# Seven of 391 gathered tiles fetched row by row by SyncE in a graph layer

### What is the reference?

```
weights = einsum('rb,bio->rio', coefficients, bases)      # 16 x 128 x 128
out = x @ w_self.T                                        # 3125 x 128
msg[e] = x[dst[e]] @ weights[type[e]]                     # 50000 x 128
out = out.at[src[e]].add(msg[e])
y = layernorm(x + out)                                    # over 128 features, eps 1e-5
```

### What does the change do?

SyncE (SP) takes over 7 tiles: one of the first set, two of the second, four of the third. They are inserted in the order of tiles at places 72, 121, 170, 219, 268, 317 and 358. For each set, VectorE copies the row numbers of its tiles, TensorE turns them from a column into a row by a matmul with the identity, and VectorE copies them back as integers. SP waits for the whole table, loads eight numbers at a time into registers and issues a DMA for each row, 128 for a tile, into one of two buffers. TensorE takes such a tile from that buffer. GpSimd gathers the other 384 tiles, into 28 buffers instead of 32. The third and fourth sets' sorting is spread over slightly other places.

```diff
+BY_SP = (1, 2, 4, 0)
+SP_AT = (72, 121, 170, 219, 268, 317, 358)
...
-RG = 32
+RG = 28
...
-BEGIN = (None, None, 30, sum(NEW[:2]) + 8)
-SPAN = (None, None, sum(NEW[:2]) - CARRY - RR - 2 - 30, NEW[2] - CARRY - RR - 12)
+BEGIN = (None, None, 30, SET_AT[2] + 20)
+SPAN = (None, None, SET_AT[2] - RR - 2 - BEGIN[2], SET_AT[3] - RR - 4 - BEGIN[3])
...
+            for s in range(RY):
+                sp.wait_ge(y_stored[s], stored(max(q for q in range(NB) if q % RY == s)))
+            for f, n in enumerate(SP_AT):
+                i, t, _ = ORDER[n]
+                no = t - (TILES[i] - BY_SP[i])
+                sp.wait_ge(fetch_ready, i + 1)
+                if f >= 2:
+                    sp.wait_ge(summed, SP_AT[f - 2] + 1)
+                for p in range(0, P, GP):
+                    _, numbers = nc.values_load_multi_w_load_instructions(
+                        fetch_i[no:no + 1, i, p:p + GP], engines=[mybir.EngineType.SP], min_val=0, max_val=NODES * TYPES - 1,
+                        skip_runtime_bounds_check_because="it is the row of a node and a type")
+                    for c, number in enumerate(numbers):
+                        sp.dma_start(fetch[p + c:p + c + 1, f % 2, :], table[bass.ds(number, 1), :]).then_inc(fetched[f % 2], 16)
...
-            for n in range(GATHERS):
+            for g, n in enumerate(GATHER_AT):
...
-                if n >= RG and n % GU == 0:
-                    pool.wait_ge(summed, min(n + GU, GATHERS) - RG)
+                if g >= RG and g % GU == 0:
+                    pool.wait_ge(summed, GATHER_AT[min(g + GU, GATHERS) - RG - 1] + 1)
...
-                nc.vector.scalar_tensor_tensor(sidx[:, i, 0:t], table_hi[:, 0:t], 0.0, table_lo[:, 0:t], ALU.max,
-                                               ALU.add).then_inc(indices_ready, 1)
+                step(nc.vector.scalar_tensor_tensor(sidx[:, i, 0:t], table_hi[:, 0:t], 0.0, table_lo[:, 0:t], ALU.max, ALU.add))
+                dve.sem_inc(indices_ready, 1)
...
+            def want_rows(i):
+                f = BY_SP[i]
+                nc.vector.tensor_copy(fetch_f[:, 0:f], sidx[:, i, TILES[i] - f:TILES[i]]).then_inc(fetch_known, 1)
+
+            def turned_rows(i):
+                f = BY_SP[i]
+                dve.wait_ge(fetch_turned, i + 1)
+                dve.wait_ge(prefix_ready, i + 2)
+                nc.vector.tensor_copy(fetch_i[0:f, i, :], ps[0:f, 7, 384:384 + P]).then_inc(fetch_ready, 1)
...
             for i in range(BATCHED, SETS):
+                want_rows(i - 1)
                 count_blocks(i, one_sum)
                 prefix_at[i] = n - RR + 1
                 one_sum()
+                turned_rows(i - 1)
...
+            def turn_rows(i):
+                pe.wait_ge(fetch_known, i + 1)
+                nc.tensor.matmul(ps[0:BY_SP[i], 7, 384:384 + P], fetch_f[:, 0:BY_SP[i]], ident[:, :], start=True,
+                                 stop=True).then_inc(fetch_turned, 1)
...
-                pe.wait_ge(gathered[n % RG], 16 * (n // RG + 1))
+                if n in SP_AT:
+                    f = SP_AT.index(n)
+                    tile = fetch[:, f % 2, :]
+                    pe.wait_ge(fetched[f % 2], 16 * P * (f // 2 + 1))
+                else:
+                    g = GATHER_AT.index(n)
+                    tile = gath[:, g % RG, :]
+                    pe.wait_ge(gathered[g % RG], 16 * (g // RG + 1))
```

More of the change, by code:

```diff
@@ L58 @@
 SPREAD = 1 << 15
+BY_SP = (1, 2, 4, 0)
+SP_AT = (72, 121, 170, 219, 268, 317, 358)
 STEP = 6
-ORDER = [(i, t, None) for i in range(LAST) for t in range(CARRY, TILES[i])]
-BEFORE_LAST = len(ORDER)
+ORDER = [(i, t, None) for i in range(LAST) for t in range(CARRY, TILES[i] - BY_SP[i])]
 narrow = iter(range(WIDE, TILES[LAST]))
@@ L66 @@
     ORDER += [(LAST, next(narrow), None) for _ in range(STEP)] + [(LAST, w, w)]
-WIDE_DONE = len(ORDER) - BEFORE_LAST
+WIDE_END = len(ORDER) + len(SP_AT)
 ORDER += [(LAST, t, None) for t in narrow]
-GATHERS = len(ORDER)
+for n, tile in zip(SP_AT, [(i, TILES[i] - BY_SP[i] + f, None) for i in range(SETS) for f in range(BY_SP[i])]):
+    ORDER.insert(n, tile)
+TOTAL = len(ORDER)
+BEFORE_LAST = TOTAL - TILES[LAST]
+WIDE_DONE = WIDE_END - BEFORE_LAST
 SET_AT = [next(n for n, o in enumerate(ORDER) if o[0] == i) for i in range(SETS)]
@@ L72 @@
 NARROW_AT = [n for n, (_, _, w) in enumerate(ORDER) if w is None]
-assert GATHERS == sum(NEW)
+GATHER_AT = [n for n in range(TOTAL) if n not in SP_AT]
+GATHERS = len(GATHER_AT)
+assert TOTAL == sum(NEW) and len(SP_AT) == sum(BY_SP) and max(SP_AT) < WIDE_AT[-1]
 PARTIAL = 6
 EARLY = NB - PARTIAL
-RG = 32
+RG = 28
 RR = 12
@@ L220, in rgcn @@
         sq = xT_whole[:, 0:4, :]
+        fetch = sb("fetch", [P, 2, D], F32)
+        fetch_f = sb("fetch_f", [P, max(BY_SP)], F32)
+        fetch_i = sb("fetch_i", [max(BY_SP), SETS, P], I32)
         hsum = sb("hsum", [P, NB], F32)
@@ L277, in rgcn @@
         gathered = [sem(f"gathered{i}") for i in range(RG)]
+        fetched = [sem(f"fetched{i}") for i in range(2)]
+        fetch_known = sem("fetch_known")
+        fetch_turned = sem("fetch_turned")
+        fetch_ready = sem("fetch_ready")
         rowoh_ready = sem("rowoh_ready")
@@ L381, in _, with gather @@
                 pool.dma_start(rows[q * P:(q + 1) * P, :], gath[:, 0:TYPES, :].rearrange("p t o -> p (t o)")).then_inc(filled, 16)
-            def gather(n):
-                i, t, _ = ORDER[n]
+            def gather(g):
+                i, t, _ = ORDER[GATHER_AT[g]]
                 nc.gpsimd.indirect_dma_start(
-                    out=gath[:, n % RG, :], out_offset=None, in_=table[:, :],
+                    out=gath[:, g % RG, :], out_offset=None, in_=table[:, :],
                     in_offset=bass.IndirectOffsetOnAxis(ap=sidx[:, i, t:t + 1], axis=0)
-                ).then_inc(gathered[n % RG], 16)
+                ).then_inc(gathered[g % RG], 16)
             pool.wait_ge(filled, 16 * PARTIAL)
@@ L405, in _ @@
                     nc.gpsimd.nop(nofuse=True)
-                if n >= RG and n % GU == 0:
-                    pool.wait_ge(summed, min(n + GU, GATHERS) - RG)
+                if g >= RG and g % GU == 0:
+                    pool.wait_ge(summed, GATHER_AT[min(g + GU, GATHERS) - RG - 1] + 1)
                     nc.gpsimd.nop(nofuse=True)
-                gather(n)
+                gather(g)
         @block.scalar
@@ L485, in _ @@
                 if bank < XG - 1:
-                    done = act.value_load(ends_i[0:1, 2 * bank + 1:2 * bank + 2], min_val=BEFORE_LAST + WIDE_DONE, max_val=GATHERS)
+                    done = act.value_load(ends_i[0:1, 2 * bank + 1:2 * bank + 2], min_val=BEFORE_LAST + WIDE_DONE, max_val=TOTAL)
                     act.wait_ge(summed, done)
                 else:
-                    act.wait_ge(summed, GATHERS)
+                    act.wait_ge(summed, TOTAL)
                 for q in range(nodes.start, nodes.stop):
@@ L738, in _ @@
             read_words(0)
+            want_rows(0)
             count_blocks(1)
+            turned_rows(0)
             count_down(1)
@@ L773, in _ @@
                 read_words(i)
-            sums(None, GATHERS)
+            sums(None, TOTAL)
             for bank in range(XG):
@@ L891, in _ @@
                 if q == 11:
+                    turn_rows(0)
                     block_prefix(1)
@@ L928, in add_tile @@
                         last = nc.tensor.matmul(acc[:, bass.ds(col + c * P, P)], rowoh[:, m % RR, c * P:(c + 1) * P],
-                                                gath[:, n % RG, :], start=False, stop=False, skip_group_check=True)
+                                                tile, start=False, stop=False, skip_group_check=True)
                 else:
@@ L938, in add_tile @@
                                      skip_group_check=True).then_inc(self_added, 1)
-            for n in range(GATHERS):
+            for n in range(TOTAL):
                 for i in range(BATCHED, SETS):
                     if n == prefix_at[i]:
+                        turn_rows(i - 1)
                         block_prefix(i)
```

### What does the profiler show before the change?

One profiled execution on the slowest core, in us unless ns is written; L12 is line 12 of the kernel. 1 busy time (PEld: TensorE's weight loads), 2 busy tenths in 40 slices (PEclk: granted clock), 3 DMA queues, 4 the chain that ended last, 5 costly groups with the idle time before them and its releaser, 6 DMA issues.

```text
span 608.4 us, 11118 instructions
## 1 busy us (share of the span) xinstructions
PE 484.7 (80%) x3449; PEld 418.1 (69%) x3449; DVE 363.2 (60%) x1336; ACT 331.7 (55%) x776; POOL 396.0 (65%) x417
## 2 busy tenths in 40 slices
PE   7299999766976777766677777866789999999955
PEld 3278888556965656655565666855679999999854
DVE  7579878979986566646877665765322212322351
ACT  2386785300996676620047666763252667666372
POOL 6100004878777777777777777777777777777773
PEclk9689999977989898897779889999758999999976
DMA  7898887611222121221221222221222222222233
GB/s 222 311 398 364 334 366 290 247 49 43 55 52 53 53 53 52 54 53 53 52 53 52 53 53 54 53 53 52 53 55 54 54 53 53 53 53 54 53 92 95
DMA packets 26325, 65.40 MB, mean 107 GB/s; under 512 B 9030, under 2 KB 15024, under 8 KB 22304
## 3 DMA queue, kind: packets, MB, share of 16 engines
q0 software_dynamic: 13376, 31.94, 19.1%
q1 hardware_dynamic: 11226, 30.51, 13.0%
q10 hardware_dynamic: 1670, 2.26, 1.3%
HBM read 29.53 MB, written 35.15 MB: 106 GB/s over the span
## 4 chain that ended last, share of the span: by engine, by line
PE 34%; POOL 31%; DMA 15%; issue 13%; DVE 5%; ACT 1%; POOLq 0%; ACTq 0%; DVEq 0%
POOL gath L385 31%; DMA gath<-table,sidx 11%; PE ps L928 11%; PE ps L932 7%; PE ps L841 4%; PE ps L843 4%; PE ps L842 4%; PE ps L861 2%; DMA ytile<-weights 2%; DVE x_sb L710 1%; DMA bases_sb<-in_bases 1%; DVE rank L566 1%; DMA weights<-ytile 1%; PE ps L798 1%; PE ps L875 1%
## 5 line engine op out<-in xcount | busy, mean ns | idle before, releaser
L385 POOL DMA_INDIRECT gath<-table,sidx x391 | 383.3, 980 | 184.9 <-issue 105.4
L928 PE MATMUL ps<-gath,x_sb 128*128 128x128 f32 x1512 | 272.6, 324 | 80.7 <-DVE x_sb L710 42.3
L928 PEld LDWEIGHTS ps<-gath,x_sb 128*128 128x128 f32 x1512 | 224.7, 221 | 116.6 <-issue 115.9
L710 DVE TENSOR_SCALAR x_sb<-iota_row,srow 128x256 f32<-128x256 f32 x378 | 135.0, 361 | 201.8 <-PE ps L928 195.6
L461 ACT ACTIVATE slotoh<-bases_sb,code_f 128x128 f16<-128x128 f16 x510 | 162.9, 390 | 142.0 <-DVE tileoh L667 140.0
L932 PE MATMUL ps<-gath,ytile 128*128 128x128 f32 x650 | 75.7, 276 | 1.3 <-DMA gath<-table,sidx 1.0
L932 PEld LDWEIGHTS ps<-gath,ytile 128*128 128x128 f32 x650 | 73.6, 192 | 3.0 <-issue 2.8
L470 ACT ACTIVATE ytile<-iota_node,snode 128x3200 f32<-128x3200 f32 x13 | 38.5, 2963 | 65.9 <-PE ps L932 46.7
L667 DVE TENSOR_SCALAR tileoh<-one_tile,tile_f 128x136 f16<-128x136 f16 (+1 forms) x255 | 73.5, 289 | 0.0
L454 ACT COPY ytile<-ps 128x512 f32<-128x512 f32 x100 | 58.5, 590 | 22.2 <-PE ps L843 15.3
L666 DVE TENSOR_SCALAR bases_sb<-one_slot,slot_f 128x128 f16<-128x128 f16 x255 | 66.0, 260 | 0.0
(11 more groups left out here) (138 smaller groups left out, 270.1 us busy)
## 6 DMA issues: line engine op xcount, KB each, us to landing
table<-ytile SPq DMA_DIRECT2D x25, 1024.0 KB, 4.4
gath<-table,sidx POOLq DMA_INDIRECT x391, 2.6
table<-gath POOLq DMA_DIRECT2D x6, 1024.0 KB, 7.3
out<-ytile SPq DMA_DIRECT2D x6, 256.0 KB
weights<-ytile SPq DMA_DIRECT2D x2, 512.0 KB, 3.4
ytile<-weights SPq DMA_DIRECT2D x2, 512.0 KB, 12.0
bases_sb<-in_bases ACTq DMA_DIRECT2D x1, 512.0 KB, 6.2
x_sb<-in_x ACTq DMA_DIRECT2D x1, 256.0 KB, 6.7
```

The lines of the kernel that those rows point to most:

```text
L385: nc.gpsimd.indirect_dma_start(out=gath[:, n % RG, :], out_offset=None, in_=table[:, :], in_offset=bass.IndirectOffsetOnAxis(ap=sidx[:, i, ...
L710: nc.vector.tensor_scalar(rowoh[:, m % RR, :], iota_row[:, :], srow[:, i, t:t + 1], None, ALU.is_equal).then_inc(rowoh_ready, 1)
L928: last = nc.tensor.matmul(acc[:, bass.ds(col + c * P, P)], rowoh[:, m % RR, c * P:(c + 1) * P], gath[:, n % RG, :], start=False, stop=Fals ...
```

### What were the times without the change?

| what | value |
|---|---|
| three runs, median (lowest to highest) | 610.78 us (607.67 to 611.89) |
| the profiled execution, its span | 610.39 us, 608.4 us |
| TensorE matmul, busy | 484.7 us (80%) |
| VectorE, busy | 363.2 us (60%) |
| ScalarE, busy | 331.7 us (55%) |
| GpSimd, busy | 396.0 us (65%) |
| indirect gathers, of GpSimd | 391, 383.3 us, the first at 97.6 and the last at 598.9 us |
| share of the chain that ended last: PE, POOL, DMA, issue | 34%, 31%, 15%, 13% |

### Did it help?

Slower: a run takes 2.8% more time than it did.

The changed kernel took 628.17 us (median; 627.24 to 628.45) against 609.67 us (607.67 to 611.89) for the kernel before: the ratio is 1.0284, with a 95% interval of 1.0249 to 1.0318. It is slower by 18.5 us, where 602.5 us was forecast. The profiled execution has a span of 626.5 us.

The account below looks back on a forecast made before the run. The prediction took GpSimd's gathers to bound the kernel after the table is stored: 610.8 us less 7 x 1.25 = 8.7 us gives 602 us, if SP keeps up. It forecast 602.5 us, range 599 to 636 us.

Parts of the forecast that it names:

- GpSimd paces the gathers, and 7 fewer save 8.7 us: After the table is stored, GpSimd's gathers pace the kernel at 1.25 us each; 7 fewer save 8.7 us.
- 28 buffers for 32 cost nothing: In GpSimd's gather buffering, 28 buffers for 32 still hold 35 us of gathers, so no cost was put on them.
- SyncE's time for a tile: On SP's fetches: 128 DMA issues at 41 to 48 us plus 16 loads at 10 to 30 us, 51 to 78 us.
- the case in which SyncE keeps up: SP's issues at the lower cost and short loads fit in 61 us a tile; held likelier, giving about 602 us.
- When SyncE could begin: SP's last four tiles begin only near 315 us, with the third set's numbers; last due near 560, 61 us each.
- The slow case: SP needs 72 us a tile, last tile near 603 us, PE waits, kernel about 642 us; slower by over 1%: 0.32.

### Why was the prediction wrong?

**The main cause.** SyncE is too slow for the places that its tiles were given. It needs 67.0 us for a tile (469 us for 7). The first six tiles stand 49 places apart, 61 us at 1.25 us a gather, and the seventh only 41 places behind the sixth, 52 us. So SyncE loses 6 us with each tile, and 15 us with the last. Its lead for the first tile is used up by the third, and TensorE waits for each of the last four, 35.8 us in all. With SyncE's work left as it was but nobody waiting for it, the kernel took 604.7 us. With the register loads cut from 16 to 1 a tile (53 us a tile) it took 602.6 us, and with six tiles 54 places apart, 604.0 us. The kernel before took 610.8 us beside these three; the change took 628.2 us against 609.7 us for the kernel before.

**How the lateness becomes time.** With a quick SyncE (one register load for a tile) the seventh tile is added at 556 us; in the changed kernel it lands at 588.6 us. The last of the wide tiles, which add to all nodes, comes close behind: its last matmul started at 572.0 us before the change and at 598.1 us after, 26.1 us later. Behind that point the kernel before took 608.4 - 572.0 = 36.4 us, since the last gathers were still to come, until 599 us, and the layer norm ran beside them. The changed one took 626.5 - 598.1 = 28.4 us, set by seven groups of the layer norm, one behind the other on ScalarE. 26.1 - 8.0 = 18.1 us is the difference of the two spans. The waits' 35.8 us were not lost whole, as TensorE found gathered tiles in the buffers after each and made part of them up. Its clock took a small share: after the longest wait, 13.5 us, the granted clock was 0.50 until 592.6 us, and 16 matmuls took 3.77 us there, where 16 like them took 2.05 us before the change.

**GpSimd paces the gathers, and 7 fewer save 8.7 us: about right, where TensorE doesn't wait.** Without the wait the kernel was 6.1 us faster than before (interval 3.7 to 7.8), with the quick SyncE 8.2 us (4.8 to 9.8), and with six tiles taken from GpSimd instead of seven 6.8 us, where six would save 7.5 us. In each the last gather started 7 to 9 us earlier than the 598.9 us before the change.

**28 buffers for 32 cost nothing: right.** Alone they gave 611.3 us against 610.8 us. With a late SyncE, where GpSimd once stood 11.3 us for want of a free buffer, 32 were not tried.

**SyncE's time for a tile: the step that failed.** The prediction put the issues at 41 to 48 us and the loads at 10 to 30 us, 51 to 78 us together, and then held it likelier that an issue at the lower cost and short loads fit in 61 us. Nothing in the rows favoured the lower end, and the middle of its own range, 65 us, was over the limit. The tile took 67.0 us, inside that estimate, as the kernel's 628.2 us was inside the stated range; what failed is the choice of the case in which SyncE keeps up. The loads did come out low: 783 ns each, and 0.95 us each by what the kernel with one load for a tile saved, so 13 to 15 us a tile. The rows came out above their range: 52 us where 41 to 48 us were put. The DMA instruction itself takes only 225 ns, less than the 320 to 378 ns taken for it, but two register instructions and the gaps between all of them bring a row to 0.41 us. What stood in the issues' durations before was not the distance from one to the next.

The trace of the kernel before had a nearer row for the issues. SyncE's first loads of the edges, which go from HBM to SBUF as the fetches do, show the distance:

```profile
0.75 0.42 SPq L300 DMA_DIRECT2D raw<-in_src  x1
1.22 0.42 SPq L300 DMA_DIRECT2D raw<-in_dst  x1
1.70 0.42 SPq L300 DMA_DIRECT2D raw<-in_etype  x1
```

They start 0.47 us apart, with 0.05 us between one and the next (the later ones stand further apart). At that distance 128 rows would be an estimated 60 us, over the limit once the register loads are added. For a register load the prediction took the idle time of PE's weight loads between 200 and 420 us, 0.6 us on average and 75.9 us in all, and that was a poor stand-in. In the same stretch the matmuls waited for one-hots and gathered tiles:

```profile
PE ps L928 <- DVE x_sb L710: 30.8, 77, 0.6
PE ps L928 <- DMA gath<-table,sidx: 23.3, 37, 1.7
```

That is 54.1 us, so most of the 75.9 us can be these waits and not register loads. That the loads came out within the 0.6 to 1.9 us taken for them was luck.

The Trainium skill (DMA: Bandwidth & Descriptors, Latency and other measured facts) gives a floor of about 600 ns for a `tensor_load`. The trace agrees with it as a floor: 687 ns was the shortest of 112, and 783 ns the median with eight registers each.

**When SyncE could begin: wrong, but without weight.** The prediction had the last four tiles wait for the third set's row numbers until 315 us. They were ready at 286 us, and SyncE came to them only at 320 us, because it was still at the first three. It worked from 118.8 us without a pause. So the test for all seven was 118.8 + 7 x 67 = 588 us against the 556 us at which the last is wanted, which leaves 62.5 us a tile.

**The slow case was named in kind, with its size off.** The prediction gave as its strongest way to the other side that TensorE waits for the last tile. It put that tile at 603 us, from 72 us a tile and the later start, and 642 us for the kernel. The tile landed at 588.6 us. The 39 us that it gave to what follows was close to the measured 38 us, though from other parts: 10 us of matmuls and 28 us of layer norm, where it had 29 us of matmuls and 10 us of tail, so the match of the two is luck.

**SyncE's DMAs beside the gathers: no harm.** With all 896 of them issued and no wait on them the gathers kept their median of 944 ns. The Trainium skill (DMA: Bandwidth & Descriptors, Rules for kernel authors) has it that issuing from several engines saves only the sequencers' issue time, as all run on the same DMA engines. The trace agrees as far as it goes: what came free was GpSimd's time to issue seven gathers, and the DMA engines had room (a busy share of 0.19 to 0.20 while SyncE fetched).

### What carries over to other kernels?

Work given to an idle sequencer has a rate and a deadline. Add up every instruction of its loop with the gaps (here 0.41 us a row and 0.8 to 0.95 us a load), multiply it out over all pieces from the moment it can start, and hold that against when each piece is wanted, the last above all; if the estimate straddles the limit, the forecast is two cases and not the better one. A helper that is a tenth too slow can cost more than it was to bring, since its backlog grows with every piece: give it fewer pieces with more room between them. Ask also what hangs on the last piece: here all of the layer norm did.

### What did the runs show of the hardware that was not expected?

- A DMA of one 512-byte row, its address in a register, takes 225 ns of SyncE's instruction stream, less than the 320 ns of a DMA of 128 rows of 8 KB; but the rows follow each other at 0.41 us, as register instructions of 37 and 29 ns and gaps of 30 to 50 ns stand between the DMAs.
- A load of eight numbers from SBUF into SyncE's registers took 783 ns in the median (687 to 942), and a load taken out saved 0.95 us.
- After 13.5 us without a matmul TensorE's granted clock was 0.50, and 16 matmuls took 3.77 us for 2.05 us before the change.
- 896 such row DMAs over 469 us left GpSimd's indirect gathers at their pace: median 944 ns before, 947 ns in the changed kernel, 944 ns with nobody waiting.
